# Head, first QKV stage and its row-maxima units as one pipeline over 512-token chunks

## The edit

The start of the kernel is cut into phases p = 0 to 5 of four slots i. In a slot, PE transposes one tile of the head, makes the units that are due, then one part of the QKV chunk of the phase before (queries, keys or values), then perhaps one of the modulation products 2 to 5. Phases 0 to 3 transpose four tiles each, phases 1 to 4 hold chunks 0 to 3, and phases 2 to 5 hold 16, 32, 48 and 64 units. DVE, ACT and POOL follow the same slots. Only the first two modulation products, with 2 MB of their weights, stay ahead of the tiles; the other 4 MB are loaded after tiles of x, in two parts. The projection's weights are loaded and converted after the first two x tiles were asked for. Tiles of x go to four buffers in place of two. From the ninth tile on the normalising product is done by ACT, and no longer by DVE. The rest of the kernel, from group 0's softmax pass on, has the same instructions; only the numbers in its waits and the turn of the three banks are shifted by 16 uses. The diff, cut to its core:

```diff
 
         def job_base(b):
 
-            return NT // 2 if isinstance(b, int) and b == 0 else NT * b
-        freed_by = ["dve"] * (NS * HG)
+            return 0 if b == 0 else NT * b - NT // 2
+        def units_of(qt):
+            first = sum(i // TPC + 1 for i in range(qt))
+            return [(u, h) for u in range(first, first + qt // TPC + 1) for h in range(HG)]
+        def phase_units(p, i):
+            return units_of(TPC * (p - 2) + i) if p >= 2 else []
+        LAST_JOBS, LAST_LEAVES, LAST_TURNS = (0, 0, 1), (0, 0), (1, 1)
+        def at_slot(p, i, slots, last):
+            return [part for part, slot in enumerate(last if p == NC_ else slots) if slot == i and 1 <= p <= NC_]
+        def mod_slot(p, i):
+            j = TPC * p + i - TPC
+            return j if 2 <= j < 6 else None
+        freed_by = []
+        for p in range(NC_ + 2):
+            for i in range(TPC):
+                freed_by += ["act"] * (p < NC_) + ["dve"] * len(phase_units(p, i))
         for b in range(B):
             for g in range(NG):
                 last = b == B - 1
...
             sp.dma_start(stage_wqkv, w_qkv.rearrange("(k p) n -> p k n", p=P)).then_inc(w_ld, 16)
-            sp.dma_start(stage_wproj, w_proj.rearrange("(k p) n -> p k n", p=P)).then_inc(w_ld, 16)
-            sp.dma_start(stage_wmod, w_mod.rearrange("(k p) n -> p k n", p=P)).then_inc(wm_ld, 16)
+            sp.dma_start(stage_wmod[0], w_mod.rearrange("(k p) n -> p k n", p=P)[:, :, 0:2 * C]).then_inc(wm_ld, 16)
+            def start_x(t):
+                sp.dma_start(end_x[:, t % TPC, :], x[0, t * P:(t + 1) * P, :]).then_inc(start_x_ld[t % TPC], 16)
             for t in range(2):
-                sp.dma_start(xs[:, t, :], x[0, t * P:(t + 1) * P, :]).then_inc(x_ld[t], 16)
+                start_x(t)
+            sp.dma_start(bqk[:], b_cols).then_inc(rope_ld, 16)
+            sp.dma_start(stage_wproj, w_proj.rearrange("(k p) n -> p k n", p=P)).then_inc(wp_ld, 16)
+            for t in range(2, TPC):
+                start_x(t)
+            sp.wait_ge(wqkv_split, 1)
+            sp.dma_start(w16_d, stage_w16).then_inc(w_st, 16)
+            sp.wait_ge(mod_row, 1)
+            sp.dma_start(mod_d[:, 0:2, :], first_rows).then_inc(mod_st, 16)
+            sp.wait_ge(mod_st, 16)
+            load_columns(0)
+            sp.wait_ge(w_st, 16)
+            load_group(0)
+            for i in range(TPC):
+                sp.wait_ge(head_norm, i + 1)
+                start_x(TPC + i)
+                if i % 2 == 1:
+                    part = i // 2
+                    sp.dma_start(stage_wmod[1][:, :, 2 * part * C:2 * (part + 1) * C], w_mod.rearrange(
+                        "(k p) n -> p k n", p=P)[:, :, 2 * (part + 1) * C:2 * (part + 2) * C]).then_inc(late_wm_ld[part], 16)
             for i, row in enumerate((b_proj, ln_g, ln_b)):
                 sp.dma_start(prow[:, i, :], row.rearrange("(a n) -> a n", a=1).to_broadcast([B, C])).then_inc(row_ld, 16)
-            sp.dma_start(bqk[:], b_cols).then_inc(rope_ld, 16)
-            sp.wait_ge(wqkv_split, 1)
-            sp.dma_start(w16_d, stage_w16).then_inc(w_st, 16)
-            sp.wait_ge(mod_row, 1)
-            sp.dma_start(mod_d[:, 0:2, :], rows[:, 0:2, :]).then_inc(mod_st, 16)
-            sp.wait_ge(mod_st, 16)
-            load_columns(0)
-            for t in range(2, NT):
-                sp.wait_ge(head_norm, t - 1)
-                load_x(0, t)
-                if t == 3:
-                    sp.wait_ge(w_st, 16)
-                    load_group(0)
-                    sp.wait_ge(mod_row, 2)
-                    sp.dma_start(mod_d[:, 2:8, :], rows[:, 2:8, :]).then_inc(mod_st, 16)
-            sp.wait_ge(mod_st, 32)
 
             def load_turn(S):
 
...
-            qkv(0, None, lambda: None, lambda: None)
+            for p in range(NC_ + 1):
+                if 1 <= p < NC_ - 1:
+                    for i in range(TPC):
+                        sp.wait_ge(head_norm, TPC * p + i + 1)
+                        start_x(TPC * (p + 1) + i)
+                if p < NC_:
+                    load_turn(p + 1)
+                if p == 3:
+                    sp.wait_ge(mod_row, 2)
+                    sp.dma_start(mod_d[:, 2:8, :], late_rows).then_inc(mod_st, 16)
+                if p >= 1:
+                    for kind in range(2):
+                        stack_halves(0, p - 1, kind)
+            sp.wait_ge(mod_st, 32)
...
                 inverse = inv_std(rstd[:, t % 2, :], mv[:, t % 2, :])
-                if b == 0:
+                if b == 0 and t < 2 * TPC:
                     inverse.then_inc(head_rstd, 1)
                 else:
                     pool.tensor_tensor(shift[:, t % 2, :], mv[:, t % 2, 0:1], neg_one[:], ALU.mult)
...
@@ -584,12 +633,16 @@
                 pool.wait_ge(tail_stats2, NT * b + t + 1)
                 inv_std(rstd2[:, t % 2, :], mv2[:, t % 2, :]).then_inc(tail_rstd2, 1)
 
-            for t in range(NT + 1):
-                if t < NT:
+            for t in range(2):
+                pool.drain()
+                head_tile(0, t)
+            for t in range(NT):
+                if t + 2 < NT:
                     pool.drain()
-                    head_tile(0, t)
-                if t >= 1:
-                    head_low(0, t - 1)
+                    head_tile(0, t + 2)
+                head_low(0, t)
+            pool.wait_ge(mod_mm, 6)
+            pool.wait_ge(mod_st, 16)
             for par in range(2):
                 pool.drain()
                 pool.memset(qk[R:RM, par, 1, :, :], M_SCALE)
...
+            act.wait_ge(w_ld, 16)
             act.activation(stage_w16[:, 0], stage_wqkv, ACT.Copy, scale=W_SCALE).then_inc(w_hi, 1)
+            act.wait_ge(wp_ld, 16)
             act.activation(wp16[:, 0], stage_wproj, ACT.Copy, scale=W_SCALE).then_inc(w_hi, 1)
 
-            act.wait_ge(col_ld, 32)
-            act.wait_ge(wproj_split, 1)
-            for t in range(NT):
-                act.wait_ge(turn_done, t + 1)
-                if t >= 2:
-                    act.wait_ge(head_done, t - 1)
+            def start_evac(t, use):
+                act.wait_ge(head_done, wait_value(t - 1))
+                act.wait_ge(ring_full, use + 1)
                 for k in range(KC):
-                    scaled = act.activation(x1[:, t % 2, k * P:(k + 1) * P], ring[t % NBK][:, k * P:(k + 1) * P],
+                    scaled = act.activation(x1[:, t % 2, k * P:(k + 1) * P], ring[use % NBK][:, k * P:(k + 1) * P],
                                             ACT.Identity, bias=colmod[:, 0, k:k + 1], scale=colmod[:, 1, k:k + 1])
                 scaled.then_inc(turn_free, 1)
+            def start_normed(t):
+                act.wait_ge(head_rstd, t + 1)
+                act.activation(wk[:, t % 2, :], end_x[:, t % TPC, :], ACT.Identity, bias=shift[:, t % 2, :],
+                               scale=rstd[:, t % 2, :]).then_inc(head_norm, 1)
+            def start_high(t):
                 act.drain()
...
-                high(0, NC_ - 1, kind)
+            def start():
+                n = 0
+                act.wait_ge(col_ld, 32)
+                act.wait_ge(wproj_split, 1)
+                act.wait_ge(rope_ld, 16)
+                for p in range(NC_ + 1):
+                    for i in range(TPC):
+                        t = TPC * p + i
+                        if t < NT:
+                            start_evac(t, n)
+                            n += 1
+                            if 2 * TPC <= t + 2 < NT:
+                                start_normed(t + 2)
+                            start_high(t)
+                        n += len(phase_units(p, i))
+                        for kind in at_slot(p, i, (1, 2), LAST_LEAVES):
+                            leave_qk(0, 0, p - 1, kind)
+                        for kind in at_slot(p, i, (3, 3), (2, 2)):
+                            high(0, p - 1, kind)
+            start()
+            act.wait_ge(mod_st, 32)
 
...
                 src = mod_banks[j][0:B, :]
                 gate = prow[:, 3, :]
                 sign = prow[:, 4, :]
+                dve.wait_ge(mod_mm, j + 1)
                 if j == 0:
-                    dve.tensor_copy(rows[:, 0, :], src)
+                    dve.tensor_copy(first_rows[:, 0, :], src)
                 elif j == 1:
-                    dve.tensor_scalar(rows[:, 1, :], src, 1.0, None, ALU.add)
+                    dve.tensor_scalar(first_rows[:, 1, :], src, 1.0, None, ALU.add)
                     dve.drain().then_inc(mod_row, 1)
                 elif j == 3:
-                    dve.tensor_copy(rows[:, 5, :], src)
+                    dve.tensor_copy(late_rows[:, 3, :], src).then_inc(mod_read, 1)
                 elif j == 4:
...
+            dve.scalar_tensor_tensor(stage_w16[:, 1], stage_wqkv, W_SCALE, stage_w16[:, 0], ALU.mult,
+                                     ALU.subtract).then_inc(wqkv_split, 1)
+            for j in range(2):
+                mod_rows(j)
+            for t in range(2):
```

(203 more changed lines are left out.)

1 line of the change is left out of this document (removed).

## The computation

```python
# x: (4, 2048, 512) f32, 16 heads of 32
mod = (silu(c) @ wmod).reshape(B, 6, 1, -1)
sa, ca, ga, sb, cb, gb = mod[:, 0], ..., mod[:, 5]      # ga, gb kept at 0.25 or more from zero
h = layernorm(x) * (1 + ca) + sa
qkv = h @ W_qkv + b_qkv
q, k = rope(q), rope(k)
att = softmax(where(causal, q @ k.T / sqrt(32), -1e9))
x = x + ga * ((att @ v) @ W_proj + b_proj)
h = layernorm(x) * (1 + cb) + sb
# second block: its attention picks 4 // 16 = 0 tokens, so it adds nothing to h
x = x + gb * (layernorm(h) * ln_g + ln_b)
```

## The kernel as it stood

| what | value |
|---|---|
| median of 3 runs | 3261.88 us (3260.14 to 3275.57) |
| the profiled execution's own time | 3263.36 us |
| its span | 3261.6 us |
| PE busy | 3008.8 us (92%) |
| DVE busy | 2491.3 us (76%) |
| ACT busy | 1842.8 us (57%) |
| POOL busy | 1586.5 us (49%) |
| mean granted TensorE clock | 0.969 |

### Its profile

How to read it: one execution, slowest core, us unless ns; L and a number is a source line. 1 busy time by engine, 2 the same in 40 slices (tenths; PEclk the granted TensorE clock), 3 DMA queues, 4 the chain that set the end, 5 groups by cost and what they waited for, 6 DMA issues and landing times.

```text
span 3261.6 us, 59116 instructions
## 1 busy us (share of the span) xinstructions
PE 3008.8 (92%) x21664; PEld 1157.1 (35%) x21664; DVE 2491.3 (76%) x4214; ACT 1842.8 (57%) x3651; POOL 1586.5 (49%) x1586
## 2 busy tenths in 40 slices
PE   3699999999999999999999999999999999999896
PEld 1324343434343332434333243433424333342222
DVE  4597777777768788777877878777887878878477
ACT  2406565786655555786555555587555555455541
POOL 2303435382516556272654726366472645627355
PEclk8759999999999999999999999999999999999997
DMA  5403030413031120413114031321314122031121
GB/s 209 110 1 73 14 77 14 99 43 73 17 99 38 47 78 27 103 45 84 44 43 104 30 96 34 68 65 32 97 33 118 40 49 67 28 78 46 56 79 61
DMA packets 180875, 205.27 MB, mean 63 GB/s; under 512 B 21460, under 2 KB 137428, under 8 KB 179428
## 3 DMA queue, kind: packets, MB, share of 16 engines
q1 hardware_dynamic: 180584, 201.50, 23.1%
HBM read 114.09 MB, written 36.50 MB: 46 GB/s over the span
## 4 chain that ended last, share of the span: by engine, by line
PE 41%; issue 20%; DVE 13%; POOL 11%; POOLq 7%; ACT 3%; DVEq 2%; DMA 2%; SPq 1%; ACTq 1%
PE ring L1171 8%; PE ps_out L1221 8%; DVE mpart L911 8%; PE ps_scores L1207 7%; POOL psum L538 5%; PE ps_scores L1145 5%; PE ps_den L1238 4%; PE ps_den L1244 3%; POOL psum L537 3%; PE ring L1193 2%; PE ps_scores L1157 2%; POOLq L573 2%; POOLq L511 2%; POOLq L565 1%; ACT prob L739 1%
## 5 line engine op out<-in xcount | busy, mean ns | idle before, releaser
L739 ACT ACTIVATE prob<-ps_scores 128x512 f32<-128x512 f32 (+3 forms) x2560 | 1251.8, 537 | 950.1 <-PE ps_scores L1210 457.6
L911 DVE TENSOR_REDUCE mpart<-ring 128x1 f32<-128x512 f32 (+3 forms) x2560 | 1406.3, 599 | 356.6 <-PE ring L1171 191.0
L1171 PE MATMUL ring<-qk 96*128 96x512 f16 (+3 forms) x2560 | 875.0, 364 | 64.6 <-DVE mpart L911 46.7
L1207 PE MATMUL ps_scores<-qk 98*128 98x512 f16 (+3 forms) x2560 | 861.9, 350 | 44.4 <-ACT prob L739 36.2
L537 POOL TENSOR_TENSOR psum<-prob 128x512 f32<-128x512 f32 x360 | 480.6, 1335 | 387.2 <-ACT prob L739 305.7
L1221 PE MATMUL ps_out<-prob,v 128*32 128x512 f32 (+3 forms) x5120 | 602.0, 542 | 0.0
L1171 PEld LDWEIGHTS ring<-qk 96*128 96x128 f16 x2560 | 235.5, 98 | 857.6 <-DVE mpart L911 590.2
L538 POOL TENSOR_TENSOR psum<-prob 128x512 f32<-128x512 f32 x360 | 480.4, 1334 | 0.0
L1207 PEld LDWEIGHTS ps_scores<-qk 98*128 98x128 f16 x2560 | 245.8, 98 | 362.7 <-ACT prob L739 227.1
L1145 PE MATMUL ps_scores<-hT,wg 128*128 128x512 f16 x1536 | 346.1, 382 | 4.6 <-POOL hT L528 3.5
L556 POOL TENSOR_TENSOR xs<-xs,bc 128x512 f32<-128x512 f32 x60 | 81.0, 1350 | 432.0 <-DMA xs<-in_L_attn_x_dram 430.7
(11 more groups left out here) (128 smaller groups left out, 2581.9 us busy)
## 6 DMA issues: line engine op xcount, KB each, us to landing
qk<-half SPq DMA_DIRECT2D x384, 128.0 KB, 3.5
turn<-in_rope_dram SPq DMA_DIRECT2D x64, 512.0 KB, 4.6
xs<-in_L_attn_x_dram SPq DMA_DIRECT2D x124, 256.0 KB, 2.8
attn_out_T<-ot SPq DMA_DIRECT2D x63, 256.0 KB, 2.2
otin<-attn_out_T SPq DMA_DIRECT2D x30, 512.0 KB, 4.5
out_dram<-x SPq DMA_DIRECT2D x60, 256.0 KB, 2.1
wg<-w_qkv_halves SPq DMA_DIRECT2D x16, 768.0 KB, 5.1
qk<-in_L_wmod_dram SPq DMA_DIRECT2D x1, 6144.0 KB, 26.8
```

Source lines behind the costliest of these rows:

```text
L739: act.activation(prob[:, s % 3, p, h % 2, 0:w], ps_scores[(HG * s + h) % NBK][:, 0:w], ACT.Exp, scale=SCALE).then_inc(exp_done, 1)
L911: dve.tensor_reduce(mpart[:, h, qt, kc:kc + 1], ring[use % NBK][:, 0:w], AX.X, ALU.max).then_inc(ring_free, 1)
L1171: mm = pe.matmul(ring[use % NBK][:, 0:w], qk[0:R, G % 2, 0, h, qt * P:(qt + 1) * P], qk[0:R, G % 2, 1, h, kc * QC:kc * QC + w], start=True ...
L1207: mm = pe.matmul(ps_scores[k % NBK][:, 0:w], qk[0:RM, par, 1, h, kt * P:(kt + 1) * P], qk[0:RM, par, 0, h, cq * QC + q0:(cq + 1) * QC], st ...
```

## A guess before measuring

The prediction took the gain as bounded by the start, before the next group's first chunk product at 232.1 us. Between 43 us saved at full clock and nothing at half clock it took 22 us: 3240 us, range 3220 to 3263.

## Timing with the edit

The kernel now needs 0.52% more time.

The changed kernel takes 3281.21 us (median of 13 runs, 3275.43 to 3293.66) against 3264.27 us before (13 runs beside it). The ratio is 1.0052, 95% interval 1.0039 to 1.0064: 0.5% slower, some 17 us (13 to 21). The forecast was 3240 us.

A forecast was written before the change was run, and what follows sets the result against it.

The forecast's parts named there:

- the 22 forecast: Whole kernel: predicted saving of 22 us, half of the difference between full clock (43 us saved) and half clock (nothing saved).
- The head starts at 34 us, 21 us early: Before the first transposed tile: four modulation products and 4 MB of weights go behind; 34 us stay ahead, about 21 saved.
- Only the start changes: Up to the next group's first chunk product, at 232.1 us: the gain is bounded by this part; what follows stays.
- DVE's units can't shrink: Units from 148.3 to 232.1 us keep DVE busy throughout, so their 84 us on DVE stay.
- The sum by phases: Pipeline at the start: 13 + 22 + 25 + 27 + 33 + 34 = 154 us at full PE clock, about 198 at half.
- the middle is taken: Pipeline at the start: PE's clock should lie between full and half, so half of the difference, 22 us, is saved.
- the sum at half clock: Pipeline at the start: each chunk takes 15.7 us of PE, about 198 us in all, an end at 232, nothing saved.
- The full-clock end at 188 us: Pipeline at the start with PE at full clock: 154 us in all, an end at 188 us, 43 us saved.
- The slots, in which each engine waits for the others in order, may add stalls: Pipeline at the start: waits between engines in the slots add some stalls; with half clock throughout, 3268 us.
- my strongest way to no gain: Pipeline at the start: half clock through all phases plus some stalls in the slots gives 3268 us.

The follow-up runs named there:

- five variants of the changed kernel: Changed kernel with units two slots later (3258.79 us), one slot later (3258.88), PE's chunk products before units (3276.57), DVE's statistics before units (3277.13), two slots later plus statistics first (3255.41).

## Review

### Why the prediction was wrong

The main cause of the 0.5%: at the head of phases 2, 3 and 4 of the new pipeline PE stands still for 10.4, 13.8 and 11.6 us, because the first instruction of the phase that isn't a transpose is a maxima unit on queries and keys whose last f16 halves were made in the last slot of the phase before and still have to be put in place (stacked) by six DMAs. With every unit one slot later, nothing else moved, the kernel took 3258.88 us and its ratio to the kernel before was 0.9982; with two slots 3258.79 us and 0.9963, in place of 1.0052. So the wait is worth 23 to 29 us (each uncertain by some 6), more than the whole loss of 17. Without it the change would have been a gain, of 6 to 12 us and not of the 22 forecast.

Call pipeline the stretch from ACT's first transposed tile to the first chunk product of the next group. The forecast had it begin at 34 us and last 176 us, so that the next group's stage begins at 210 us. In the trace it begins at 243.1. Of these 33 us the later start is 2.9, the wait for the halves 23.2 (with the units two slots later the pipeline took 183.0 us and not 206.2), and 7.0 are what that kernel still takes above 176.

Point by point:

- *The head starts at 34 us, 21 us early.* Nearly right: ACT begins to leave the first tile at 36.89 us and not at 55.23, 18.3 us early. It waits for the columns of the modulation to come back from memory.
- *Only the start changes.* Right for the larger part. Of 15.3 us between the two profiled executions, 11.0 are lost before the next group's stage begins, 0.7 from there to the last group's values products and 3.6 behind these. The last part (375.0 us before, 378.6 after) was 378.0 us or more in the traces of five variants of the changed kernel as well, and 375.6 in the sixth, without modulation products 2 to 5. DVE is busy for 274.4 us of it before and 277.8 after with the same 431 instructions: some operations took longer, the six of one line 6.5 us in all in place of 4.5. The part in the middle was 4 to 9 us longer than before in all of these six variants. Why is open; no run was made for it.
- *DVE's units can't shrink.* Right: the units are 84 us of DVE before and 85 after. In the new order DVE waits 50 us for them in all (it waited 0.7 before), and 28 with the units two slots later.
- *The sum by phases: the clock decides between 154 and 198 us for the pipeline, and the middle is taken.* This is the step that failed. The clock did come out between its two levels, but the pipeline took 206.2 us, longer than the sum at half clock, though the granted clock was 0.69 on the mean of it (0.62 in the same part before). The sum counted each phase's work on PE and DVE and has no term for the way from one phase to the next: the rotary turn, the halves, the six DMAs, 10 to 14 us of waiting three times. The chunk products and the values took 43.7 us of PE in place of 36.0 before, so the lower clock under them did cost some 8 us, but that is what the range from 154 to 198 allowed for. (The full-clock end at 188 us is 44 us ahead of 232.1 and not 43; the 22 us are half of 44.)
- *The slots, in which each engine waits for the others in order, may add stalls.* Together with half clock throughout this was my strongest way to no gain, at 3268 us, and a loss of over 0.5% had a chance of 0.05. The price was too low: the wait for the halves is such a stall, and apart from it PE waits 15.0 us, six times, for banks that ACT holds. With DVE's statistics ahead of the units this fell to 7.3 us and the kernel took 3277.13 us (ratio 1.0024, 9 us gained).

Even without the holes the overlap as such saved nothing: with the units two slots later the pipeline took 183.0 us, against 176.85 us for the parts one after the other, and the kernel's gain of 12 us is the earlier start alone. What the pipeline has more is modulation products 2 to 5 and their rows, which were ahead of the head before. With these left out as well it took 178.3 us in the trace, still not less than 176.85. DVE had been busy for 131 of the 177 us before, so with DVE's work unchanged a perfect overlap could have given 46 us at most. My reading of why it gave none is that PE's transposes and chunk products and DVE's other work share the same three banks and slots and alternate rather than overlap; no run shows this by itself.

The Trainium skill, "DMA: Bandwidth & Descriptors", section "Rules for kernel authors", advises to issue a DMA early, to compute, and to wait for it late. This trace agrees: at the third hole the last of the six stacking DMAs is issued 3.8 us after the first and takes 3.2 us from there, and PE waits for all of it. The change put the wait first and the work that could have covered it behind.

### What to carry to other kernels

When stages are cut into chunks and interleaved, write down for each chunk the time from the last instruction of its producer to the moment its data can be read, with every engine and DMA between, and put a slot of other work there in each in-order queue; a sum of busy times by phase doesn't see it. One slot was enough here (23 of 29 us, and no wait for a stacking DMA left). And before pipelining, compare the idle time of the busiest engine in the serial form (46 us here) with what the new order must wait for: the holes (36 us) and the waits for banks that ACT holds (15 us) are more than that.

### What the runs showed of the hardware

POOL slows an operation of DVE in the start. Timeline of DVE, kernel after: the same normalising operation, alone and beside POOL's 1.15 us subtraction. (The tile that the rows call psum lies in SBUF.)

```profile
37.28 0.55 DVE L900 TENSOR_SCALAR wk<-psum,mv,rstd 128x512 f32<-128x512 f32 x1 [1.07 <-POOL rstd L559]
...
44.77 1.29 DVE L900 TENSOR_SCALAR wk<-psum,mv,rstd 128x512 f32<-128x512 f32 x1 [1.08 <-POOL rstd L559]
```

And POOL's own rows, alone and beside DVE:

```profile
39.17 1.15 POOL L577 TENSOR_TENSOR hT<-x,hT 128x512 f16<-128x512 f32 x1 [1.99 <-ACT hT L727]
...
44.62 1.15 POOL L577 TENSOR_TENSOR hT<-x,hT 128x512 f16<-128x512 f32 x1
```

DVE's operation takes 0.55 us alone and 1.29 us when POOL's subtraction (44.62 to 45.77 us) runs at its start; early in the pipeline that happens at four tiles. POOL's subtraction takes 1.15 us either way. The Trainium skill, "SBUF — State Buffer", section "Who interferes with whom", tells of a port pair that DVE and GpSimd share and that the one which issues first holds for a whole instruction. The durations agree with that: POOL's begins 0.15 us before DVE's and is not slowed, and DVE's ends 0.29 us after POOL's.

The granted clock of PE was 0.50 in the last stretch of units of both kernels, with PE counted as busy for 96% of it and more. At this clock the product of a full unit is counted with 0.61 us on PE and its maxima with 0.68 us on DVE, and one unit follows another after 0.60 us. PE looks full there, but the loads of its weights wait for DVE to free a bank for most of the 84 us of the units (kernel before, 148 to 232 us):

```profile
PEld ring L1171 <- DVE mpart L911: 66.3, 143, 4.2
```

So I take DVE for the limit of this stretch and not PE; no run with another clock was made.
